# All query and key units ahead of V, five homes for their parts, and a smaller share of maxima ahead of attention

**Profiler page.** One profiled execution on the slowest core, in us unless ns is written; L12 is line 12 of the kernel. 1 busy time (PEld: TensorE's weight loads), 2 busy tenths in 40 slices (PEclk: granted clock), 3 DMA queues, 4 the chain that ended last, 5 costly groups with the idle time before them and its releaser, 6 DMA issues. The chain is left out here.

```text
span 446.0 us, 6312 instructions; the slowest of 8 cores (436.3 to 446.0 us)
## 1 busy us (share of the span) xinstructions
PE 370.1 (83%) x2290; PEld 195.0 (44%) x2290; DVE 285.2 (64%) x541; ACT 211.1 (47%) x338; POOL 133.8 (30%) x142
## 2 busy tenths in 40 slices
PE   0889947078497999899999999999999984869986
PEld 0667835045264434333343333343433231348774
DVE  4399733036197898698888978878878003227862
ACT  1533322101213676476755767767558762401651
POOL 1866972204813203102613026521134210200000
PEclk9999979559599999899999999999999995959969
DMA  7901222313333873122234232322011021800001
GB/s 210 336 27 54 85 87 98 129 37 71 112 112 97 218 175 98 71 61 78 97 78 121 75 85 87 101 77 89 26 50 51 3 91 25 207 12 0 1 1 47
DMA packets 21491, 38.79 MB, mean 87 GB/s; under 512 B 4564, under 2 KB 11220, under 8 KB 21460
## 3 DMA queue, kind: packets, MB, share of 16 engines
q1 hardware_dynamic: 18804, 36.16, 28.0%
q10 hardware_dynamic: 2656, 2.23, 1.6%
HBM read 27.64 MB, written 10.60 MB: 86 GB/s over the span
## 5 line engine op out<-in xcount | busy, mean ns | idle before, releaser
L1043 ACT ACTIVATE probs<-bank_pair 128x1024 f32<-128x1024 f32 (+1 forms) x192 | 147.9, 813 | 86.8 <-PE bank_pair L1097 86.0
L238 DVE TENSOR_REDUCE row_max<-bank 128x1 f32<-128x384 f32 (+3 forms) x152 | 91.5, 637 | 24.7 <-PE bank L213 23.6
L1097 PE MATMUL bank_pair<-q_stack,k_stack 98*128 98x512 bf16 (+3 forms) x384 | 94.1, 332 | 6.2 <-PEq L479 2.4
L1007 POOL TENSOR_SCALAR_AFFINE_SELECT probs<-probs 128x512 f32<-128x512 f32 x64 | 41.2, 644 | 176.4 <-ACT probs L1043 176.4
L206 PE MATMUL bank<-k_stack,q_stack 96*128 96x512 bf16 (+3 forms) x330 | 92.0, 335 | 1.1 <-ACT out_raw L961 0.6
L1114 PE MATMUL bank<-probs,v_group 128*32 128x512 f32 (+3 forms) x768 | 84.0, 511 | 9.8 <-DVE out_raw L961 6.6
L238 DVE TENSOR_REDUCE row_max_early_keys<-bank 128x1 f32<-128x512 f32 x112 | 71.2, 685 | 10.1 <-PE bank L206 9.9
L1097 PEld LDWEIGHTS bank_pair<-q_stack,k_stack 98*128 98x128 bf16 x384 | 30.7, 99 | 57.6 <-ACT probs L1043 23.7
L206 PEld LDWEIGHTS bank<-k_stack,q_stack 96*128 96x128 bf16 x330 | 30.2, 98 | 48.2 <-DVE row_max_early_keys L238 13.9
L213 PE MATMUL bank<-causal,ident_b 128*128 128x128 bf16 (+2 forms) x152 | 37.7, 248 | 0.0
L1114 PEld LDWEIGHTS bank<-probs,v_group 128*32 128x32 f32 x768 | 15.8, 110 | 37.2 <-issue 22.3
(11 more groups left out here) (196 smaller groups left out, 516.6 us busy)
## 6 DMA issues: line engine op xcount, KB each, us to landing
out_by_group<-out_raw SPq DMA_DIRECT2D x7, 512.0 KB, 4.4
w_in<-in_w_in SPq DMA_DIRECT2D x12, 256.0 KB, 8.3
q_stack<-q_parts SPq DMA_DIRECT2D x16, 192.0 KB
k_stack<-k_parts SPq DMA_DIRECT2D x16, 192.0 KB
q_stack<-in_x SPq DMA_DIRECT2D x8, 256.0 KB, 7.5
q_parts<-parts SPq DMA_DIRECT2D x16, 128.0 KB
q_stack<-q_parts SPq DMA_DIRECT2D x16, 128.0 KB
k_stack<-k_parts SPq DMA_DIRECT2D x16, 128.0 KB
```

Of the source, the lines that this page charges most:

```text
L238: dve.reduce_max(to, bank[:, 0:heads * width].rearrange("p (h k) -> p h k", h=heads), AX.X).then_inc(s.s_taken, 1)
L1007: pool.affine_select(out=t, in_=t, compare_op=ALU.is_ge, fill=0.0, base=0, pattern=[[0, z.GH], [1, P]], channel_multiplier=-1).then_inc(s_ ...
L1043: act.activation(probs[step % RING][:, 2 * pair:2 * pair + 2, 0:w], st[pair][:, :, 0:w], ACT.Exp, scale=z.HD ** -0.5).then_inc(s_exp, 1)
L1097: mm = pe.matmul(st[pair][:, h % 2, 0:z.CT - q0(step)], ks[g % RING][0:z.ROWS + MP, kb // z.TT, h, kb % z.TT * P:(kb % z.TT + 1) * P], qs[ ...
```

**Timings so far.**

- median of 3 runs: 449.15 us (447.61 to 450.84)
- profiled execution: 447.69 us, span of its slowest core 446.0 us
- TensorE busy: 370.1 us (83%)
- VectorE busy: 285.2 us (64%)
- ScalarE busy: 211.1 us (47%)
- GpSimd busy: 133.8 us (30%)
- mean granted TensorE clock: 0.920 of full speed

**Task.**

```python
h = layernorm(x)
q, k, v = h @ wq, h @ wk, h @ wv            # 32 heads of 16
q, k = q * cos + rotate_half(q) * sin, k * cos + rotate_half(k) * sin
s = where(causal, q @ k.T / sqrt(16), min)
x = x + (softmax(s) @ v) @ wo
h = layernorm(x)
coeffs = softmax((mean(h) @ Wq.T) @ lora_keys.T / sqrt(128))     # 8 experts
x = x + h @ W_org.T + sum_e coeffs[e] * (h @ lora_down[e]) @ lora_up[e]
```

**Modification.** All eight units are multiplied first, then all eight V tiles. Parts rotate through five homes instead of three; the three further ones lie in the raw weights' buffers, which are free by then. V tiles rotate through five banks, the single one and the four halves of the units' banks. The parts of unit 5 (the second unit of chunk 1) are made before the rotation of unit 6. The maxima of group 0 that are taken in the projection end with the first chunk's turn (12 items instead of 42), spread over the last four V tiles. The turn of group 0, chunk 0 comes right after its tiles, no longer five tiles later. The second chunk's 27 tiles, its turn and what lies around them go into steps 0 to 3 of slot 0 as 4, 8, 10 and 13 items, and its rows are loaded by ScalarE in step 3.

```diff
-                        if k == min(at + (2 if key == (0, z.NC - 1) else 5), len(whole) - 1)]
+                        if k == min(at + {(0, 0): 0, (0, z.NC - 1): 2}.get(key, 5), len(whole) - 1)]
...
-        s.before = s.turn_at[0, z.NC - 1] + 1
+        s.before = s.turn_at[0, 0] + 1
+        s.first_slot = [s.before, 16, 24, 34, s.turn_at[0, z.NC - 1] + 6]
...
-            s.until[g] = s.before + (s.until[2] - s.before) * (g + 1) // 3
+            s.until[g] = s.last_tile[0, 1] + (s.until[2] - s.last_tile[0, 1]) * (g + 1) // 3
...
     def slot(s, g, step):
         lo, hi = s.until[g - 1] if g else s.before, s.until[g]
+        if g == 0 and step < s.z.TT:
+            return tuple(s.first_slot[step:step + 2])
+        if g == 0:
+            lo, left = s.first_slot[-1], s.SPREAD[-1] - s.SPREAD[s.z.TT]
+            return tuple(lo + (hi - lo) * (s.SPREAD[n] - s.SPREAD[s.z.TT]) // left for n in (step, step + 1))
...
-        parts.append(wraw[1][:, :].bitcast(BF16).rearrange("p (n e t) -> p n e t", n=3, e=2))
+        parts += [wraw[k][:, :].bitcast(BF16).rearrange("p (n e t) -> p n e t", n=3, e=2) for k in range(1, z.DC)]
+        HOMES = len(parts)
...
-        AFTER_UNIT = [(0, (0, 0)), (1, (0, 0)), (2, (0, 5)), (3, (5, 11))]
-        LATE = list(range(z.TT, z.KT))
-        CUTS = len(LATE) * z.DC
+        SOON = NU + 1
+        CUTS = z.KT * z.DC
+        EARLY_CUTS = CUTS // 2
+        MAX_CUTS = [row_max.before * max(0, n - EARLY_CUTS) // (CUTS - EARLY_CUTS) for n in range(CUTS + 1)]
...
+        v_banks = [pv[:, :]] + [pu[:, n // 2, n % 2, :] for n in range(4)]
...
-                    if n:
+                    if n and n - 1 != SOON:
                         rest_of(n - 1)
+                    if n == SOON:
+                        rest_of(n)
...
-                wait(act, s_put[n % 3], 6 * DMA * (n // 3))
+                wait(act, s_put[n % HOMES], 6 * DMA * (n // HOMES))
...
-                    if i == 1 and p:
-                        store_v(AFTER_UNIT[p - 1][0])
...
-                    if i or p:
+                    if NU * i + p and NU * i + p - 1 != SOON:
                         part2(i, p - 1)
+                    if NU * i + p == SOON:
+                        part2(i, p)
...
-            for n in LATE:
+            for n in range(z.KT):
                 store_v(n)
-                if n == LATE[-2]:
+                if n == z.KT - 2:
                     row_max.load_rows(act, 0, 0)
-            row_max.load_rows(act, 0, 1)
...
+                    if 2 <= n <= SOON:
+                        part3(dve, n - 2)
+                    if n == SOON:
+                        part3(dve, n - 1)
+                        part3(dve, n)
...
-                if k == 0 and n < LATE[0]:
-                    wait(pe, s_vout, n)
-                elif k == 0:
-                    pe.wait_ge(s_prod, 2 * (NU * z.NC - 1 + late_slot(n)[0]))
+                if k == 0 and 0 < n < len(v_banks):
+                    pe.wait_ge(s_prod, 2 * (NU * z.NC - 2 + (n - 1) // 2 + 1))
+                elif k == 0 and n:
+                    pe.wait_ge(s_vout, n - len(v_banks) + 1)
...
-                    if i == 1:
-                        tile, (first, end) = AFTER_UNIT[p]
-                        for k in range(z.DC):
-                            project_v(tile, k)
-                            fill_maxima(first + (end - first) * k // z.DC, first + (end - first) * (k + 1) // z.DC)
             for cut in range(CUTS):
-                project_v(LATE[cut // z.DC], cut % z.DC)
+                project_v(cut // z.DC, cut % z.DC)
                 fill_maxima(MAX_CUTS[cut], MAX_CUTS[cut + 1])
...
+                    if (g, step) == (0, z.TT - 1):
+                        row_max.load_rows(act, 0, 1)
```

More of the change, by code:

```diff
@@ L251, in turns_before @@
         for key, k in s.turn_at.items():
-            if at >= 0 and k in range(*s.slot(*divmod(at, steps))):
+            if at >= s.z.TT and k in range(*s.slot(*divmod(at, steps))):
                 yield key
@@ L532, in project_phase @@
         s_p3 = sem("part3_ready")
-        s_put = [sem(f"parts_stored{n}") for n in range(3)]
+        s_put = [sem(f"parts_stored{n}") for n in range(HOMES)]
         s_setup = sem("pool_setup")
@@ L540, in project_phase @@
         ORDER = [(0, 1, 2, 3), (0, 2, 1, 3)]
-        AFTER_UNIT = [(0, (0, 0)), (1, (0, 0)), (2, (0, 5)), (3, (5, 11))]
-        LATE = list(range(z.TT, z.KT))
-        CUTS = len(LATE) * z.DC
-        lo, hi = AFTER_UNIT[-1][1][1], row_max.before
-        MAX_CUTS = [lo + (hi - lo) * n // CUTS for n in range(CUTS + 1)]
+        SOON = NU + 1
+        CUTS = z.KT * z.DC
+        EARLY_CUTS = CUTS // 2
+        MAX_CUTS = [row_max.before * max(0, n - EARLY_CUTS) // (CUTS - EARLY_CUTS) for n in range(CUTS + 1)]
         block = ctx.enter_context(nc.Block())
-        def late_slot(n):
-            return divmod(n - LATE[0], 2)
+        v_banks = [pv[:, :]] + [pu[:, n // 2, n % 2, :] for n in range(4)]
         def v_bank(n):
-            return pv[:, :] if n < LATE[0] else pu[:, late_slot(n)[0], late_slot(n)[1], :]
+            return v_banks[n % len(v_banks)]
         def store_part(eng, i, p, part):
@@ L561, in store_part @@
                 dst = to[g:g + z.GH, part, half].rearrange("g e h t -> g (e h) t")
-                eng.dma_start(dst, parts[n % 3][:, part, half, :]).then_inc(s_put[n % 3], DMA)
+                eng.dma_start(dst, parts[n % HOMES][:, part, half, :]).then_inc(s_put[n % HOMES], DMA)
         @block.sync
@@ L585, in load_first_stacks @@
                 for n in first:
-                    sp.wait_ge(s_put[n % 3], 6 * DMA * (n // 3 + 1))
+                    sp.wait_ge(s_put[n % HOMES], 6 * DMA * (n // HOMES + 1))
                 stacks.load(sp, g, tc)
@@ L605, in _ @@
             load_first_stacks(1, 1)
-            for n in range(NU * z.NC - 3, NU * z.NC):
-                sp.wait_ge(s_put[n % 3], 6 * DMA * (n // 3 + 1))
+            for n in range(NU * z.NC - HOMES, NU * z.NC):
+                sp.wait_ge(s_put[n % HOMES], 6 * DMA * (n // HOMES + 1))
         def split_rest(eng, n, k):
@@ L617, in part3 @@
             eng.wait_ge(s_p2, n + 1)
-            eng.tensor_tensor(parts[n % 3][:, 2], rest[:, :, :], parts[n % 3][:, 1], ALU.subtract).then_inc(s_p3, 1)
+            eng.tensor_tensor(parts[n % HOMES][:, 2], rest[:, :, :], parts[n % HOMES][:, 1], ALU.subtract).then_inc(s_p3, 1)
         def turned(i, t):
@@ L662, in rest_of @@
                 pool.wait_ge(s_p1, n + 1)
-                pool.tensor_tensor(rest[:, :, :], rot[:, n % 2], parts[n % 3][:, 0], ALU.subtract).then_inc(s_rest, 1)
+                pool.tensor_tensor(rest[:, :, :], rot[:, n % 2], parts[n % HOMES][:, 0], ALU.subtract).then_inc(s_rest, 1)
                 if n >= POOL_PART3:
@@ L705, in part1 @@
                 act.wait_ge(s_rot, 2 * n + 2)
-                act.copy(parts[n % 3][:, 0], rot[:, n % 2]).then_inc(s_p1, 1)
+                act.copy(parts[n % HOMES][:, 0], rot[:, n % 2]).then_inc(s_p1, 1)
             def part2(i, u):
                 act.wait_ge(s_rest, NU * i + u + 1)
-                act.copy(parts[(NU * i + u) % 3][:, 1], rest[:, :, :]).then_inc(s_p2, 1)
+                act.copy(parts[(NU * i + u) % HOMES][:, 1], rest[:, :, :]).then_inc(s_p2, 1)
             def store_first_part(i, u):
@@ L741, in _ @@
                     part1(i, p)
-                    if i or p:
+                    if NU * i + p and NU * i + p - 1 != SOON:
                         part2(i, p - 1)
+                    if NU * i + p == SOON:
+                        part2(i, p)
                     store_first_part(i, p)
-            store_v(AFTER_UNIT[-1][0])
             part2(z.NC - 1, NU - 1)
-            for n in LATE:
+            for n in range(z.KT):
                 store_v(n)
-                if n == LATE[-2]:
+                if n == z.KT - 2:
                     row_max.load_rows(act, 0, 0)
-            row_max.load_rows(act, 0, 1)
         @block.vector
@@ L804, in units @@
                             split_rest(dve, 2, k)
-                    if (i or u > 1) and (i, u) != (1, 3):
-                        part3(dve, NU * i + u - 2)
-                    if i == 1:
-                        row_max.take(dve, max_banks, *AFTER_UNIT[u][1])
-                    if i == 1 and u == 2:
-                        part3(dve, NU + 1)
+                    n = NU * i + u
+                    if 2 <= n <= SOON:
[3 more added lines that the diff above has]
+                        part3(dve, n)
             ln_stats(0)
@@ L823, in _ @@
             units(1)
-            row_max.take(dve, max_banks, MAX_CUTS[0], MAX_CUTS[-1])
+            row_max.take(dve, max_banks, 0, row_max.before)
         @block.tensor
@@ L901, in _ @@
                         transpose(1, 2 * p - 1)
-                    if i == 1:
-                        tile, (first, end) = AFTER_UNIT[p]
-                        for k in range(z.DC):
-                            project_v(tile, k)
```

(4 more changed lines are left out.)

**Predicted.** Between 49 and 150 us TensorE was taken as bound by three waits, together 31.9 us, not by work. Attention 40 us earlier, less 14 and 4, gives about 22 us gained: 428 us, range 418 to 440.

**Outcome.** New time over old: 1.0185, so slower.

The changed kernel took 457.49 us (median of 4 runs, 454.81 to 460.58) against 449.3 us before on the same chip, a ratio of 1.0185 with a 95% interval of 1.0104 to 1.0267.

What follows compares the result with a forecast made beforehand.

Steps and rivals of the forecast that it cites:

- first exponentials come near 102 us instead of 142.48, 40 us earlier: Start of attention: after V until about 97 us and the exposed row load, first exponentials near 102 us, 40 us earlier.
- the step before it: Projection, stacks of group 0: first stacks near 80 us and second near 88, TensorE waiting some 4 us for products.
- The chain of parts: Projection with five homes: about 5 us per unit, unit 4's third part near 65 us, unit 5's near 70.
- The first subtraction: Attention steps 0 to 3: thirty put-off items need about 20 us of VectorE; with second row load, some 14 us back.
- the second: Rest of slot 0, after step 4: six more items give back about 4 us.
- The way to the other side: Slot 0: VectorE paces, idling TensorE falls to the lower clock, ending at 455 us; slower by over 1% given 0.05.

**Why the prediction was wrong.**

The prediction was 428 us, a gain of 22: attention starting 40 us earlier, less 14 us for the maxima put off into steps 0 to 3, less 4 us in the rest of slot 0. The kernel became about 8 us slower. The border below is the end of the projection block, where all engines meet ahead of attention; the last mask is GpSimd's last instruction of attention.

- **The failing step is "first exponentials come near 102 us instead of 142.48, 40 us earlier".** They came at 131.82 us, 10.7 earlier. The prediction took the projection to end when TensorE is through with V, and never asked when SyncE is through with its stores and loads; the border waits for both. TensorE finished V and the first turn at 112.8 us (forecast: 97) and then waited 17.9 us for the border, for which the prediction had 5 us and only the row load. With the stores of two of the eight units left out, the first score came at 114.92 us instead of 130.72, 6.7 us of it because TensorE was through with V earlier and 9.1 because the wait was shorter, and 14.7 of these 15.8 us reached the end of attention. Even then the kernel took 0.984 of the time before, a gain of about 7 us and not of 22.
- **The same queue spoiled the step before it.** The chain of parts was forecast well (third parts of units 4 and 5 near 65 and 70 us, measured 65.50 and 70.06; the cast at 61.17 us before, which the prediction gives to unit 3, is unit 4's first). But it was taken that the stacks land some 15 us after the first of them. SyncE came to unit 4's stores at 69.33 us, needed 7.74 us for them and 5.4 for the loads, and these landed 13.4 us later: TensorE's wait for the stacks ended at 96.06 us, not near 80. The change removed ScalarE's wait for a store and made unit 4's third part 11 us earlier, but the stack loads behind its stores went out only 2 us earlier (77.25 against 79.30).
- **The first subtraction was right, the second not shown.** On core 7 steps 0 to 3 took 22.6 us instead of 9.0, that is 13.6 against the 14 forecast, and 13.5 to 15.8 on the six cores at full clock. After step 4 another 3.8 us were lost on core 7, against 4, but that is the largest of the six: they range from -1.0 to 3.8, mean 1.5, so the agreement is in part luck. With 10.6 in the place of 40, core 7's sum is 10.6 - 13.6 - 3.8 = -6.8, by construction its last mask's delay of 6.75 us.
- **The main cause of the slowdown is the shift of 30 maxima past the border.** Before, TensorE and VectorE took them ahead of attention. In the changed kernel there is an empty stretch for them, 112.8 to 130.7 us, and the change leaves it empty and does them after it, where they hold up step 4. With the new projection and all 42 items ahead of attention, they filled 112.8 to 130.5 us, attention started at 132.10 us, and its last mask came 14.0 us earlier than in the changed kernel and 4.7 earlier than before (380.68 against 394.67 and 385.40); on three other cores it came 3.3 to 8.7 us earlier than before. With the shift alone, on the old projection, the kernel took 467.45 us, a ratio of 1.0313 (1.0007 to 1.0618), and its last mask came 12.0 us late. So the projection half gains and the shift loses more.
- **The way to the other side was named with the right place, and its reason is a smaller part.** It put 455 us, near the measured 457.49, on VectorE pacing slot 0 and TensorE's clock falling. In the first 22.6 us of attention on core 7 VectorE was busy 19.42 us and TensorE 18.90, so which of them paced it is not shown; together they took what the prediction had priced. The granted clock in steps 0 to 3 was 0.90 on cores 0 and 7 but 0.77 to 0.78 on cores 1, 4, 5 and 6, where these steps took 24.7 to 24.9 us; before it was 0.81 on all six. So on four cores about 2.2 us go with the lower clock; most of the loss is there on the two others as well.
- **What stays open** is what sets the pace of the stores. With the second parts' stores moved to ScalarE's queue, two of them held ScalarE for 7 to 8 us and the first score came only 1.4 to 2.8 us earlier, so it is not SyncE's order alone. With two units' stores left out, stack loads issued at the same time landed 5.7 us earlier, so stores under way beside the loads are a part of it. With the loads of one group moved behind the border, attention started 7.7 us earlier on the core shown, but ended only 3.1 us earlier, and the second row load took 6.9 us from issue to use instead of 2.7; on other cores it ended between 3.2 us later and 7.5 earlier.

**What to carry to other kernels.**

A block ends with its last engine, and that may be a queue that only issues DMAs: before taking a start to move up, list when each engine and each queue has done its last work, the issuing ones too. Here the kernel before already showed it, with SyncE's last stack load at 134.9 us and attention at 141; a gain beyond a few microseconds had to shorten that queue. And work that can fill a wait should stand ahead of the wait: the 30 items moved the start of attention by about 1 us when done ahead of the border (132.10 against 131.18 us on one core, 131.86 against 130.72 on another), and behind it they cost 12 to 15 us at the end of attention.

**What was not expected of the hardware.**

Issuing a store is not always short. Four stores of 128 KB held SyncE for 7.0 to 11.3 us, single ones for 0.55 to 8.73 us, while the core's DMA engines were 0.34 busy and moved 103 GB/s (66 to 130 us). Two of them took ScalarE 1.1 to 1.2 us while it had few, and up to 8.2 us when it issued twice as many. And a row load of 8 KB, 2.0 to 2.7 us from issue to use at step 4 of the changed kernel, made TensorE wait 7.8 us for the first score of attention with the second parts stored by ScalarE and 8.8 us with two units' stores left out; in both SyncE issued stack loads at about the same time.
